# Sorting edges by tile: one indirect write per batch of 16 columns in place of one per column

### What does this kernel compute?

```python
# layer 0, graph part
e_ob = sigmoid(s_src[src] + s_dst[dst] + att_b)
ev = exp(e_ob - max(e_ob, axis=0))
attn = ev / segment_sum(ev, src, n)[src]
heads = [segment_sum(attn[:, l:l + 1] * h_em[dst], src, n) for l in range(4)]
# layer 0, dense part: a shared MLP and 4 experts of which 2 are taken
# layer 1, graph part (rows = src, cols = dst, vals = edge_weight)
agg = segment_sum(vals[:, None] * feats[cols], rows, n)
degree = segment_sum(vals, rows, n)
out = feats + relu((agg / degree[:, None]) @ W.T + b)
# layer 1, dense part: the half of the nodes with the highest score goes through an MLP
```

### Which lines change?

The record shrinks from three words to two: the row within two tiles and `dst` are packed into one number of at most 2^22, and the weight is the second. Columns are handled in batches of 16. The vector engine makes one one-hot for the whole batch and, from it and a count of equal tiles within a partition's 16 edges, each edge's rank within its tile and batch. Sixteen bf16 matmuls add the counts up. A one-hot of the rank (48 wide) is multiplied by the code on DVE and by the weight on ACT; sixteen f32 matmuls with the tile one-hot as weights then bring, for each tile on its partition, up to 48 records of the batch together. One indirect DMA per batch writes each tile's run of 48 records at the tile's next place; what stands behind the true count is overwritten by the tile's next run, so each write waits for the one before it. A tile's range is now its count plus 48, at least 2,048. After the 98 batches the program takes extra rounds over the data if any tile had over 48 edges in a batch; with none over, one round of one pair of batches runs all the same. `unpack` reads the records in another layout, decodes them in six vector operations and transposes three planes.

```diff
-REC = 3
+REC = 2
+RUN = 48
+WINDOWS = -(-SLOTS * P // RUN)
+JUNK = P * CS + RUN
+CODE = 1 << 14
...
-            ch.link(dve.tensor_copy(e.row, e.src))
+            ch.link(dve.tensor_scalar(e.code, e.src, 1.0, float(CODE), ALU.add, ALU.mult))
+            dve.wait_ge(edges_loaded, 32)
+            ch.link(dve.tensor_tensor(e.code, e.code, e.dst, ALU.add))
...
-            ch.link(dve.tensor_scalar(nslots[:, :], totals_ps[:, 0:T + 1], float(MIN_SLOTS), None, ALU.max))
+            ch.link(dve.tensor_scalar(nslots[:, :], totals_ps[:, 0:T + 1], float(RUN), float(MIN_SLOTS), ALU.add, ALU.max))
...
+        def passes(eng, pair, end, begin):
+            pair(0, 0, False)
+            with eng.Fori(1, TR // 2) as k:
+                pair(2 * k, 2 * k, False)
+            end()
+            eng.wait_ge(extra_ready, 1)
+            _, (rounds, pairs) = nc.values_load_multi_w_load_instructions(extra[0:1, 0:2], engines=(eng.engine,), min_val=1,
+                                                                          max_val=max(WINDOWS, TR // 2))
+            rounds, pairs = eng.snap(rounds), eng.snap(pairs)
+            with eng.Fori(0, rounds) as r:
+                begin(r)
+                with eng.Fori(0, pairs) as k:
+                    pair(r * TR + 2 * k + TR, 2 * k, True)
...
+            def pair(v, b, again):
                 for h in range(2):
-                    pool.wait_ge(recs_ready, 2 * k + (h + 1))
-                    pool.wait_ge(slots_ready, 2 * k + (h + 1))
-                    pool.sem_inc(halves, 1)
-                    for s in range(h * HALF, (h + 1) * HALF):
-                        nc.gpsimd.indirect_dma_start(core.sorted, bass.IndirectOffsetOnAxis(ap=slot_at[:, s:s + 1], axis=0),
-                                                     rec[:, s, :], None).then_inc(scattered[h], 16)
+                    if not (at_start(v) and h == 0):
+                        pool.wait_ge(scattered[1 - h], v * 8 + 16 * h)
+                    pool.sem_inc(left, 1)
+                    pool.wait_ge(at_ready, v + (h + 1))
+                    pool.wait_ge(run_ready, v + (h + 1 + EARLY))
+                    pool.sem_inc(issued, 1)
+                    nc.gpsimd.indirect_dma_start(runs_v, bass.IndirectOffsetOnAxis(ap=at[:, h:h + 1], axis=1),
+                                                 run[:, h, :], None).then_inc(scattered[h], 16)
+                    if again and h == 1:
+                        pool.wait_ge(scattered[1], v * 8 + 16)
+                        pool.sem_inc(issued, 1)
...
+            def batch(v, b, h, middle):
+                cols = bass.ds(b * SLOTS + h * SLOTS, SLOTS)
+                ch = Chain(dve, col_own, (v + h) * COL_STEPS)
+                if not (at_start(v) and h == 0):
+                    ch.wait()
+                dve.wait_ge(ranks_psum, v + (h + 1))
+                dve.wait_ge(wide_ready, v + (h + 1))
+                tiles = e.tile[:, cols]
+                dve.tensor_tensor(onehot[:, h, :, :], core.iota_f[:, 0:TR].unsqueeze(1).broadcast_to([P, SLOTS, TR]),
+                                  tiles.unsqueeze(2).broadcast_to([P, SLOTS, TR]), ALU.is_equal).then_inc(onehot_ready, 1)
+                ch.link(dve.tensor_tensor(same[:, :, :], tiles.unsqueeze(2).broadcast_to([P, SLOTS, SLOTS]),
+                                          tiles.unsqueeze(1).broadcast_to([P, SLOTS, SLOTS]), ALU.is_equal))
+                ch.link(dve.tensor_tensor(same[:, :, :], same[:, :, :], earlier[:, :, :], ALU.mult))
+                ch.step(dve.tensor_reduce(ahead[:, :], same[:, :, :], mybir.AxisListType.X, ALU.add))
+                middle()
+                dve.wait_ge(ranks_psum, v + (h + 1 + EARLY))
+                dve.wait_ge(onehot_ready, v + (h + 1))
+                dve.tensor_tensor(product[:, :, :], ranks_ps[:, h, 0:TR].unsqueeze(1).broadcast_to([P, SLOTS, TR]),
+                                  onehot[:, h, :, :], ALU.mult).then_inc(picked, 1)
+                dve.wait_ge(picked, v + (h + 1 + EARLY))
+                ch.link(dve.tensor_reduce(rank[:, :], product[:, :, :], mybir.AxisListType.X, ALU.add))
+                ch.link(dve.tensor_tensor(rank[:, :], rank[:, :], ahead[:, :], ALU.add))
+                dve.wait_ge(weights_done, (v + h) * SLOTS)
+                ch.link(dve.tensor_tensor(delta[:, :, :], window[:, :].unsqueeze(1).broadcast_to([P, SLOTS, RUN]),
+                                          rank[:, :].unsqueeze(2).broadcast_to([P, SLOTS, RUN]), ALU.is_equal))
+                dve.sem_inc(delta_ready, 1)
+                dve.wait_ge(runs_psum, v + (h + 1))
+                ch.link(dve.tensor_tensor(spread[:, h, :, 0:RUN], delta[:, :, :],
+                                          e.code[:, cols].unsqueeze(2).broadcast_to([P, SLOTS, RUN]), ALU.mult))
+                dve.sem_inc(codes_ready, 1)
+                assert ch.n == COL_STEPS, ch.n
...
+            def go(n, h, again):
+                ch = Chain(dve, go_own, n * GO_STEPS)
+                if not (isinstance(n, int) and n == 0):
+                    ch.wait()
+                dve.wait_ge(counts_ready, n + 1)
+                dve.wait_ge(left, n + 1)
+                count = counts[:, h:h + 1]
+                if again:
+                    ch.link(dve.tensor_tensor(shifted[:, :], place[:, :], skipped[:, :], ALU.add))
+                    ch.link(dve.tensor_scalar(some[:, :], count, skipped[:, :], None, ALU.is_gt))
+                    ch.link(dve.tensor_tensor(shifted[:, :], shifted[:, :], some[:, :], ALU.mult))
+                    ch.step(dve.tensor_scalar(at[:, h:h + 1], shifted[:, :], float(JUNK), float(REC), ALU.add, ALU.mult))
+                else:
+                    ch.step(dve.tensor_scalar(at[:, h:h + 1], place[:, :], float(JUNK), float(REC), ALU.add, ALU.mult))
+                    ch.step(dve.tensor_tensor(most[:, :], most[:, :], count, ALU.max))
+                    dve.sem_inc(go_own, 2)
+                    ch.n += 2
+                ch.link(dve.tensor_tensor(place[:, :], place[:, :], count, ALU.add))
+                dve.sem_inc(at_ready, 1)
+                dve.sem_inc(cnt_read, 1)
+                assert ch.n == GO_STEPS, ch.n
...
+            def batch(v, h, middle):
+                pe.wait_ge(onehot_ready, v + (h + 1))
+                pe.wait_ge(picked, v + (h + 1))
+                for c in range(SLOTS):
+                    last = nc.tensor.matmul(ranks_ps[:, h, 0:TR], core.before[:, :], onehot[:, h, c, :], start=c == 0, stop=c == SLOTS - 1)
+                last.then_inc(ranks_psum, 1)
+                middle()
+                pe.wait_ge(wide_ready, v + (h + 1 + EARLY))
+                pe.wait_ge(codes_ready, v + (h + 1))
+                pe.wait_ge(weights_done, (v + h) * SLOTS + SLOTS)
+                pe.wait_ge(cnt_read, v + (h + 1))
+                pe.wait_ge(run_ready, v + (h + 1))
+                for c in range(SLOTS):
+                    last = nc.tensor.matmul(runs_ps[:, h, 0:2 * RUN + 1], wide[:, h, c, :], spread[:, h, c, :], start=c == 0, stop=c == SLOTS - 1)
+                last.then_inc(runs_psum, 1)
...
+            def take_run(n, h):
+                act.wait_ge(runs_psum, n + (1 + EARLY))
+                act.wait_ge(cnt_read, n + 1)
+                nc.scalar.activation(counts[:, h:h + 1], runs_ps[:, h, 2 * RUN:2 * RUN + 1], ACT.Copy).then_inc(counts_ready, 1)
+                act.wait_ge(left, n + 1)
+                nc.scalar.activation(run[:, h, :].rearrange("p (r k) -> p k r", k=REC),
+                                     runs_ps[:, h, 0:2 * RUN].rearrange("p (k r) -> p k r", k=REC), ACT.Copy).then_inc(run_ready, 1)
+            def batch(v, b, h, middle):
+                act.wait_ge(onehot_ready, v + (h + 1))
+                act.wait_ge(runs_psum, v + (h + 1))
+                nc.scalar.activation(wide[:, h, :, 0:TR], onehot[:, h, :, :], ACT.Copy).then_inc(wide_ready, 1)
+                middle()
+                act.wait_ge(delta_ready, v + (h + 1))
+                for c in range(SLOTS):
+                    nc.scalar.activation(spread[:, h, c, RUN:2 * RUN], delta[:, c, :], ACT.Copy,
+                                         scale=e.weight[:, bass.ds(b * SLOTS + (h * SLOTS + c), 1)]).then_inc(weights_done, 1)
+            def pair(v, b, again):
+                def middle(h):
+                    def run_it():
+                        act.wait_ge(xnt_psum, v + (h + 1) + AHEAD)
+                        nc.scalar.activation(flat(xnt[:, :, :]), xnt_ps[:, 0:2 * P], ACT.Copy).then_inc(xnt_ready, 1)
+                        if h == 1:
+                            take_run(v, 0)
+                        elif not at_start(v):
+                            take_run(v - 1, 1)
+                    return idle if again else run_it
...
+            sp.dma_start(words[:, RAW_AT:RAW_AT + CS * REC].rearrange("p (b w) -> p b w", b=blocks),
+                         core.sorted[0:P * CS, :].rearrange("(b p e) k -> p b (e k)", b=blocks, p=P)).then_inc(loaded, 16)
...
```

(129 more changed lines are left out.)

159 lines of the change are left out of this document (78 added, 81 removed).

### Where does the old version spend its time?

One profiled execution on the slowest core, in us unless ns is written; L12 is line 12 of the kernel. 1 busy time (PEld: TensorE's weight loads), 2 busy tenths in 40 slices (PEclk: granted clock), 3 DMA queues, 4 the chain that ended last, 5 costly groups with the idle time before them and its releaser, 6 DMA issues. The chain is left out here.

```text
span 7233.3 us, 120274 instructions
## 1 busy us (share of the span) xinstructions
PE 4657.8 (64%) x19638; PEld 3132.5 (43%) x19639; DVE 4156.1 (57%) x16418; ACT 929.9 (13%) x2644; POOL 4665.3 (64%) x4775
## 2 busy tenths in 40 slices
PE   0133333333333488888888888885998999899980
PEld 0022212212212355555555555553666666666650
DVE  7755555555555466666666666663444444444433
ACT  0000000000000022222222222220111111111110
POOL 0277777777777576666666666645777777777730
PEclk9999999999999799998999899887999999999995
DMA  1000000000000322222222222233333333333324
GB/s 50 4 9 9 9 9 9 9 9 9 9 9 8 92 60 57 53 55 55 56 59 52 56 55 56 55 45 100 112 110 110 110 110 112 110 110 110 110 63 139
DMA packets 342474, 427.74 MB, mean 59 GB/s; under 512 B 171390, under 2 KB 251652, under 8 KB 341512
## 3 DMA queue, kind: packets, MB, share of 16 engines
q0 software_dynamic: 177408, 266.04, 15.6%
q1 hardware_dynamic: 111116, 106.07, 4.9%
q10 hardware_dynamic: 53628, 52.77, 2.2%
HBM read 370.37 MB, written 54.15 MB: 59 GB/s over the span
## 5 line engine op out<-in xcount | busy, mean ns | idle before, releaser
L635 POOL DMA_INDIRECT ring<-tab,idx x3184 | 3141.4, 987 | 1350.0 <-issue 920.8
L468 POOL DMA_INDIRECT sorted<-rec,slot_at x1568 | 1506.7, 961 | 838.2 <-issue 526.4
L1150 PE MATMUL agg_ps<-msg,onehot 128*128 x3944 | 1225.6, 453 | 259.0 <-DVE msg L919 129.9
L1452 DVE TENSOR_SCALAR onehot<-niota,nrow,weight 128x128 f32<-128x128 f32 x1972 | 669.1, 362 | 1046.7 <-PE agg_ps L1567 926.0
L1567 PE MATMUL agg_ps<-ring,onehot 128*128 x3944 | 1002.5, 403 | 214.0 <-SPq L1428 158.3
L1150 PEld LDWEIGHTS agg_ps<-msg,onehot 128*128 128x128 f32 x3944 | 797.4, 217 | 531.8 <-issue 423.1
L1567 PEld LDWEIGHTS agg_ps<-ring,onehot 128*128 128x128 f32 x3944 | 755.6, 198 | 456.4 <-issue 352.4
L571 PE MATMUL counts_ps<-onehot,not_before 128*128 128x101 bf16 x1568 | 386.7, 267 | 558.3 <-DVE slot_f L498 558.3
L483 DVE TENSOR_SCALAR onehot<-iota_f,rows 128x101 bf16<-128x101 f32 x1568 | 403.8, 284 | 467.6 <-PE counts_ps L571 371.1
L578 PE MATMUL counts_ps<-onehot,before 128*128 128x101 bf16 x1568 | 384.3, 272 | 294.2 <-DVE onehot L483 294.1
L919 DVE TENSOR_TENSOR msg<-ring,msg (+1 forms) x792 | 512.9, 689 | 79.4 <-ACT msg L1255 46.4
(11 more groups left out here) (258 smaller groups left out, 4942.6 us busy)
## 6 DMA issues: line engine op xcount, KB each, us to landing
chunk_rows<-chunk_row_numbers SPq DMA_DIRECT2D x101, 512.0 KB
ring<-tab,idx POOLq DMA_INDIRECT x3184, 2.5
sorted<-rec,slot_at POOLq DMA_INDIRECT x1568, 2.1
xb<-in_x ACTq DMA_DIRECT2D x25, 512.0 KB
tab<-rows ACTq DMA_DIRECT2D x25, 512.0 KB
base<-x ACTq DMA_DIRECT2D x25, 512.0 KB
base<-base SPq DMA_DIRECT2D x25, 512.0 KB, 4.6
out_rows<-base ACTq DMA_DIRECT2D x25, 512.0 KB, 5.6
```

Of the source, the lines that this page charges most:

```text
L468: nc.gpsimd.indirect_dma_start(core.sorted, bass.IndirectOffsetOnAxis(ap=slot_at[:, s:s + 1], axis=0), rec[:, s, :], None).then_inc(scatte ...
L635: core.nc.gpsimd.indirect_dma_start(ring[:, slot, 0:width], None, table, bass.IndirectOffsetOnAxis(ap=idx[:, slot:slot + 1], axis=0))\
L1150: nc.tensor.matmul(out, onehot[:, c, :], msg[:, bass.ds(q % 2, 1), c, :].rearrange("p a m -> p (a m)"), start=place == "first" and c == 0, ...
L1452: dve.tensor_scalar(onehot[:, c, :], core.niota[:, i % 2, :], core.nrow[:, bass.ds(q * CH + c, 1)], weight[:, bass.ds(q * CH + c, 1)], ALU ...
```

### What were the times without the change?

| | us |
|---|---|
| median of three runs (lowest to highest) | 7204.22 (7201.09 to 7207.41) |
| the profiled execution's own time | 7235.09 |
| its span in the profile | 7233.3 |
| PE / DVE / ACT / POOL busy over the span | 4657.8 / 4156.1 / 929.9 / 4665.3 |
| POOL, L468, indirect writes of the sort, x1568, busy | 1506.7 |
| POOL, L635, indirect gathers of both layers, x3184, busy | 3141.4 |

### What was expected?

Issue of indirect writes bounds the old sort, a DVE-ACT-PE chain of 18.8 us per batch the new: sort saves about 170 us, layers return 60, unpack 12, net 98 off 7,204: 7,106; predicted 7,105 us, 8 in 10 between 6,900 and 7,320.

### What happened to the run time?

New time over old: 0.9604, so faster.

The changed kernel took 6,913.99 us (median of four runs, 6,911.12 to 6,934.37) against 7,203.62 us (median of four, 7,201.09 to 7,207.41): a ratio of 0.9604 with a 95% interval of 0.9585 to 0.9623, 290 us less. The profiled execution of after spans 6,909.4 us, close to its median; that of before took 7,235.09 us, 31 us above its median, so the two traces differ by 324 us and not by 290.

The account below looks back on a forecast made before the run.

Parts of the forecast that it names:

- The sort is bound by the issue of its indirect writes: Sort before the change: 1,568 indirect writes take 1506.7 us to issue and set the stage's 2,054 us, 21.0 per 16 columns.
- The period of a batch: New sort: a chain across DVE, ACT and PE that each batch must finish before the next takes its ranks, 18.8 us.
- the 16 rank matmuls: New sort, PE: sixteen bf16 rank matmuls per batch, 1.9 us, priced from two in 0.45 us.
- the node tile, counts and places: New sort, per batch: the node tile's transposes and copy, the counts and the places, 2.1 us.
- the f32 matmuls: New sort, PE: sixteen f32 matmuls per batch, 32 records at 0.18 up to 0.28 us, 6.3 us.
- the hand-overs: New sort, per batch: hand-overs in the chain, 0.6 us of the period.
- ACT's weight copies: New sort, ACT: sixteen weight copies of 48 elements per batch, about 0.19 us each, 3.1 us.
- The vector terms: New sort, DVE, per batch: product 1.8 us, reduction 1.8, rank sum 0.25, comparison of 768 elements 0.95.
- all of the new sort beside the 98 periods: New sort outside its 98 batches: the empty extra pair and the constants, 40 us.
- Each tile's range of slots longer by up to 48: Both layers: ranges grow by about 33 slots on average, about 1.5%; charged 1.3% of 4,480 us, 60 us more.
- Unpack: The unpack stage: 50 more transposes and four more vector passes, 12 us more.
- The slower case that was weighed: New sort: f32 matmuls at 0.28 us per record, ACT's copies at 0.25; period 22.4 us, time about 7,460; slower had chance 0.26.

### Why the direction was right and the size wrong

The forecast was 98 us less (7,204 to 7,106), and 290 us were gained; 6,914 us lies at the lower end of the range. The mechanism, a long chain per batch in place of 16 columns and 16 writes, is what happened; the sort's saving was mis-sized, and the statement of what bound the sort before was half of the truth.

**The main cause.** The sort fell from 2,078.7 to 1,746.4 us, 332 us less (about 6 of them in the end of setup), since 98 iterations of about 21 us became 98 batches of 17.07 us and the extra pair of batches, about 48 us, that the program runs even where nothing is left over. Two limits had stood side by side: a chain of one-hots, matmuls, rank reads and node norm through the vector engine of about 20.9 us per 16 columns, and the issue of 16 indirect writes at 1.265 us each, 20.24. With a quarter of the kernel before's writes left out the sort took 18 us less, with its norm shortened by 1.75 us the kernel took 53 us less (ratio 0.9926, 0.9910 to 0.9943), and with both the sort took 191 us less. The change lowers both: 16 columns are ranked in one pass of wide operations, and one write carries what 16 did. That the single write is needed was seen when the changed kernel wrote each run in 16 pieces, with a place of its own for each of the 30 partitions that hold no tile: the period was 22.9 us on average, so 98 such batches are 2,244 us, more than the whole old sort, and the kernel was slower than before (8,080 us, part of it from the extra pair). That the batched ranks are needed follows from the quarter of the writes left out: the rest of the old iteration still took 20.8 us.

**"The sort is bound by the issue of its indirect writes": half right.** The writes followed each other 0.3 us apart, and that was read as the limit; but in the sort before the vector engine never waited for a write, and ACT, which waited 770 us for them, held POOL up for only 21 us in all. The length of the stage came from the rows, so this error did not move the forecast.

**The period of a batch, forecast 18.8 us, measured 17.07: the step that failed.** The forecast added up a chain of steps through DVE, ACT and PE. The chain was the one that the trace shows, but several of its terms were mis-sized. The difference, 1.7 us x 98 = 170 us, is more than the 98 us that were forecast as the whole gain. Term by term: the 16 rank matmuls were put at 1.9 us and took 0.89, as a stream of 16 was priced from a group of two that took 0.45 us, when one alone takes 0.27; the node tile, counts and places at 2.1 took 1.54, partly because the transposes ran right behind other matmuls (0.40 us for two, 0.69 before); the f32 matmuls at 6.3 took 5.85; the hand-overs at 0.6 took about 0.2 beyond those inside other terms. These four are 2.4 us too much. One term went the other way: ACT's weight copies at 3.1 took 3.76, 0.23 us each, as three copies of 8 elements in 0.43 us said too little of copies of 48 with a scale per partition. The vector terms were right within 0.05 us: 1.8 forecast and 1.83 and 1.82 measured for product and reduction, 0.95 and 0.96 for the comparison.

**The rest of the stage.** The old sort was put at 2,054 us by POOL's records and took 2,079 with its start and its tail, in which the last writes land and the next block begins, 25 us that were left out. Against that, all of the new sort beside the 98 periods (start, extra pair, tail) was put at 40 us and took about 73. With the 170 us of the period this makes 162, the difference between the 332 us measured and the 170 forecast for the sort.

**Each tile's range of slots longer by up to 48, which lengthens both layers: forecast 60 us more, and inside what was measured.** With the ranges widened alone in the kernel before, the time rose by 46 us, between 36 and 79. **Unpack, forecast 12 us more:** it took 2.9 more. The load of the records is a third smaller and landed in 11.1 us in place of 14.7, the transposes no longer wait for a vector pass first, and one of the three stores leaves while they run; that nearly paid for the added work.

The sum closes within 7 us: 332 less in the sort, 3 more in unpack, 46 more in the layers give 283 less, and 290 were measured.

**The slower case that was weighed** (f32 matmuls at 0.28 us per record and ACT's copies at 0.25, 22.4 us per batch) did not come: the 32 records took 6.01 us, 0.188 each, near the rate of the 25 transposes of the kernel before (4.4 us, 0.18 each) and not at that of its four table matmuls (1.13 us, 0.28 each). ACT's copies, at 0.23 us each, did come near it.

### What carries over to other kernels?

An engine that looks full is not yet the limit: follow who waits for it, and whether that wait is ever passed on (ACT waited 770 us for the old writes, the vector engine never). Where two limits lie within a few per cent, expect little from lowering one (18 and 53 us here) and much from lowering both (191). Price a stream of matmuls from a stream, not from a group of two (0.45 us for two, 0.89 for 16). Look where partitions that have nothing to write send their data: with many small writes, one shared place cost 41 us per batch here (65 us against 23.3); with one write per batch it cost nothing that shows.

### What did the runs show of the hardware?

**Many small writes to one place are slow.** In the changed kernel cut into 16 writes of 24 bytes per partition, the 30 partitions without a tile wrote to the same 384 bytes, 480 small writes a batch, and the period was 65 us (copies of the run at 1,185.83 and 1,250.50 us), 0.13 us per such write; with places of their own it was 23.3 (22.9 on average). In the extra pair all 128 partitions do so, 2,048 small writes, and POOL waited 290 us from one batch to the next (277 in the kernel with places of their own outside the pair). In the changed kernel itself the one write of 384 bytes per partition lands in 2.3 us (median from issue to landing) with its 30 repeated places, and in at most 4.0, the extra pair with 128 to one place included (from its last write to the load of the records 11.9 us pass, against 10.4 in the kernel before). So 0.13 us per repeated write does not hold there; whether the small pieces or the several writes in flight make the difference was not tried. The Trainium skill, "DMA: Bandwidth & Descriptors", section "Anatomy of one DMA — SWDGE (gpsimd) path", puts a fixed cost of about 2.0 us on each DMA of this path; the 2.3 us for 49 KB agree.

**PE's clock falls inside the new sort.** Four stretches of after (PE, PEld, DVE, ACT, POOL busy, then the granted clock):

```profile
1204.40:1207.40 3.00, 2.97 (x14) 2.97 (x15) 2.75 (x7) 1.51 (x1) 0.00 (x0) 0.50 0.19 44
1207.40:1210.20 2.80, 2.80 (x20) 2.80 (x20) 2.29 (x13) 0.00 (x0) 0.00 (x0) 0.70 0.00 0
1210.20:1211.20 1.00, 1.00 (x21) 0.96 (x19) 0.00 (x1) 0.00 (x0) 0.00 (x0) 1.00 0.00 0
...
1987.10:1988.70 1.60, 1.49 (x16) 1.28 (x16) 1.06 (x4) 1.51 (x1) 0.00 (x0) 0.50 0.00 0
```

The first three follow 9 us in which PE was idle: the f32 matmuls begin at half of the full clock (1.2 of 2.4 GHz) with 14 records in 3.0 us, 0.21 us each, and the rank matmuls behind them run at the full clock. The last is the extra pair, whose 16 rank matmuls start after 5.3 us of idle time at half clock and took 1.49 us in place of 0.89. In the sort before, where PE worked in short pieces and never idled over 4.5 us, the granted clock was 1.00 over the stage, in the new one 0.70. The Trainium skill, "TensorE: Matmul & The Clock Gate", Part 1 (The HAM clock gate), says that the clock is gated by how busy the engine has lately been; the trace agrees. What the kernel would gain if PE stayed at the full clock was not tried.
